# Cross-attention and quantised feed-forward: in tile 4, VectorE prepares a row of x behind the normalisation of o and the constants of weight chunk 7

## What was changed

VectorE's program for tile 4 gets another order. Before: `prepare_x(0)`, first half of the maxima of chunk 7, `invert_sums(4)`, second half of the maxima, `normalize_o(4)`, `scale_weights(7)`. After: the same without `prepare_x(0)`, which follows `scale_weights(7)`. No instruction is added or taken away, and no other engine's program changes.

```diff
                 first, *others = PREP_AT.get(t, (None,))
-                if first is not None:
+                if first is not None and t not in WQ_AT:
                     prepare_x(first)
...
                 chunk, *more_chunks = WQ_AT.get(t, (None,))
                 if chunk is not None:
                     weight_maxima(chunk, 0)
                 invert_sums(t)
                 if chunk is not None:
                     weight_maxima(chunk, 1)
                 normalize_o(t)
                 if chunk is not None:
                     scale_weights(chunk)
+                if first is not None and t in WQ_AT:
+                    prepare_x(first)
```

## The program it belongs to

```python
x = x + _L0_xattn_ref(_layernorm(x), ctx_1024, ctx_1024, bias, wq, wk, wv, wp, proj_b)   # 16 heads, 77 keys, D = 512
x = x + _L0_ffn_ref(_layernorm(x), w_fc, b_fc, w_proj, b_proj)
return x

def block_quant(v, m_bits, bk):                  # m_bits = 3, bk = 32, along the last dimension
    vb = v.reshape(*lead, K // bk, bk)
    amax = jnp.max(jnp.abs(vb), axis=-1, keepdims=True)
    e = jnp.floor(jnp.log2(jnp.maximum(amax, tiny)))
    scale = jnp.exp2(e - m_bits)
    return jnp.round(vb / scale) * scale         # then reshaped back

def lowprec_linear(x, w, b, m_bits, bk):
    return jnp.einsum('bsk,nk->bsn', block_quant(x), block_quant(w)) + b

def _L0_ffn_ref(x, ...):                         # 512 -> 2048 -> 512
    h = gelu(lowprec_linear(x, w_fc, b_fc), approximate=False)
    return lowprec_linear(h, w_proj, b_proj)
```

## Where the time went without the edit

| what | before |
|---|---|
| time, median of 3 runs (lowest to highest) | 199.56 us (199.0 to 211.61) |
| time of the profiled execution | 199.54 us |
| span of its slowest core (core 5), first to last instruction | 197.8 us |
| spans of the 8 cores | 195.7 to 197.8 us |
| TensorE matmul busy | 179.8 us (91%) |
| VectorE busy | 149.2 us (75%) |
| GpSimd busy | 133.8 us (68%) |
| ScalarE busy | 99.6 us (50%) |

### One profiled run, no edit

One profiled execution on the slowest core, in us unless ns is written; L12 is line 12 of the kernel. 1 busy time (PEld: TensorE's weight loads), 2 busy tenths in 40 slices (PEclk: granted clock), 3 DMA queues, 4 the chain that ended last, 5 costly groups with the idle time before them and its releaser, 6 DMA issues.

```text
span 197.8 us, 4077 instructions; the slowest of 8 cores (195.7 to 197.8 us)
## 1 busy us (share of the span) xinstructions
PE 179.8 (91%) x1092; PEld 125.7 (64%) x1092; DVE 149.2 (75%) x266; ACT 99.6 (50%) x253; POOL 133.8 (68%) x132
## 2 busy tenths in 40 slices
PE   5889959988979999997799899989989999999993
PEld 5879537866868798986588877754334444344451
DVE  1785898597695799978895945895989889877831
ACT  2047213558755375758576869334937345143040
POOL 6550555988995999999889345544489977936430
PEclk9999996999999999999999999999999999999999
DMA  5899999329999889997933700052228344293521
GB/s 151 206 300 346 319 292 302 118 57 255 265 190 332 300 203 231 256 297 180 173 63 64 45 0 2 0 56 53 55 55 100 61 108 89 80 111 96 159 106 55
DMA packets 42476, 30.31 MB, mean 153 GB/s; under 512 B 33678, under 2 KB 34775, under 8 KB 42455
## 3 DMA queue, kind: packets, MB, share of 16 engines
q1 hardware_dynamic: 42255, 30.00, 64.7%
q10 hardware_dynamic: 136, 0.03, 0.1%
q0 software_dynamic: 64, 0.03, 0.1%
HBM read 19.91 MB, written 2.12 MB: 111 GB/s over the span
## 4 chain that ended last, share of the span: by engine, by line
PE 49%; issue 15%; DVE 11%; POOL 8%; ACT 5%; DMA 5%; SPq 5%; DVEq 1%; ACTq 0%; POOLq 0%
PE psum L1047 12%; PE psum L1022 12%; POOL hid L388 6%; DMA x_all<-x 5%; PE psum L977 4%; SPq L253 3%; PE psum L966 2%; PE psum L937 2%; PE psum L934 2%; ACT prob L499 2%; PE psum L941 2%; POOL hq L391 2%; SPq L256 2%; PE psum L995 1%; PE psum L1000 1%
## 5 line engine op out<-in xcount | busy, mean ns | idle before, releaser
L466 POOL TENSOR_TENSOR hq<-hid,hmag 128x512 bf16<-128x512 f32 x24 | 24.8, 1047 | 18.7 <-DVE hid L796 18.7
L499 ACT ACTIVATE prob<-prob,nmx 128x77 f32<-128x77 f32 x128 | 34.0, 350 | 6.4 <-DVE nmx L688 6.4
L388 POOL TENSOR_TENSOR hid<-hid,hmag 128x1024 f32<-128x1024 f32 x16 | 30.6, 1914 | 6.1 <-DVE hmag L736 6.1
L391 POOL TENSOR_TENSOR hq<-hid,hmag 128x1024 bf16<-128x1024 f32 x16 | 30.7, 1917 | 2.6 <-POOL hid L388 0.5
L539 ACT ACTIVATE psum<-psum 128x512 f32<-128x512 f32 x32 | 18.4, 582 | 25.0 <-PE psum L1022 24.8
L1022 PE MATMUL psum<-wfc_t,xn 128*128 128x512 bf16 x128 | 30.3, 380 | 0.0
L1047 PE MATMUL psum<-wpj_t,prob 128*128 128x512 bf16 x128 | 29.1, 379 | 0.0
L977 PE MATMUL psum<-pairs 124*128 124x66 f32 (+1 forms) x160 | 20.8, 271 | 1.2 <-ACT pairs L507 1.1
L1047 PEld LDWEIGHTS psum<-wpj_t,prob 128*128 128x128 bf16 x128 | 12.5, 98 | 14.6
L977 PEld LDWEIGHTS psum<-pairs 124*128 124x128 f32 x160 | 19.5, 191 | 2.2 <-issue 2.0
L1022 PEld LDWEIGHTS psum<-wfc_t,xn 128*128 128x128 bf16 x128 | 11.5, 98 | 13.6 <-issue 2.3
(11 more groups left out here) (122 smaller groups left out, 354.2 us busy)
## 6 DMA issues: line engine op xcount, KB each, us to landing
bias_in<-bias SPq DMA_DIRECT2D x8, 616.0 KB, 6.3
hid<-w_fc SPq DMA_DIRECT2D x8, 512.0 KB, 10.3
hid<-w_proj SPq DMA_DIRECT2D x8, 512.0 KB, 4.9
x_all<-x SPq DMA_DIRECT2D x8, 256.0 KB, 7.4
out<-x_all SPq DMA_DIRECT2D x8, 256.0 KB, 2.3
wfc_t<-wk SPq DMA_DIRECT2D x1, 1024.0 KB, 9.6
wpj_t<-wq SPq DMA_DIRECT2D x2, 512.0 KB, 11.2
wfc_t<-wv SPq DMA_DIRECT2D x1, 1024.0 KB, 11.5
```

Of the source, the lines that this page charges most:

```text
L388: nc.gpsimd.tensor_tensor(w, w, magic, ALU.add).then_inc(wchunk_sum, 1)
L391: nc.gpsimd.tensor_tensor(by_block(hq[:, c % 2, half], NB // 2), w, magic, ALU.subtract).then_inc(wchunk_q, 1)
L466: nc.gpsimd.tensor_tensor(by_block(hq[:, t % 2, part], XB), by_block(hid_slot[t % 3][:, part], XB), spread(hmag[:, t % 2, k * XB:(k + 1) * ...
L499: last = nc.scalar.activation(part, part, ACT.Exp, bias=nmx[:, t % 2, h:h + 1])
```

## Timing with the edit

Slower: a run takes 0.79% more time than it did.

The kernel with the change took 201.56 us (median; 200.95 at best), the kernel before, timed beside it, 199.91 us. The ratio is 1.0079 with a 95% interval from 1.0052 to 1.0106: the medians differ by 1.65 us, beyond the scatter but within 2%.

What follows compares the result with a forecast made beforehand. VectorE was taken to set the pace in tile 4, with TensorE nearly full from tile 6 on. 199.56 us plus 0.7 for tile 6's later start, less a little slack, gave 200.1 us, range 198.6 to 201.2.

Steps and rivals of the forecast that it cites:

- GpSimd late, ScalarE waiting: Chunk 7 on GpSimd begins 2.2 us late; scales end about 110.8, so ScalarE's normalisation begins then instead of 110.06.
- The sum is 199.56 + 0.7: Tile 6 on TensorE begins about 0.7 us later; added to 199.56, less a little slack, this gives 200.1 us.
- The lead in tile 5: TensorE transposes o about 1.2 us earlier in tile 4; the tile behind keeps 0.8 to 1.1 us, lost before tile 6.
- the other side of the prediction: Chunk 7 faster on GpSimd or slack in ScalarE's wait: TensorE keeps about 0.9 us lead, 198.7 us; no separate chance given.
- The range: Whole kernel's time expected from 198.6 to 201.2 us, around 200.1; chance of staying within 2% 0.94.

## Afterwards

### Why the prediction was wrong

The main cause of the measured outcome (201.56 us against 199.91, ratio 1.0079) is a wait that moved from VectorE's side to GpSimd's. With the preparation of row 0 behind the constants of weight chunk 7, GpSimd, whose order stayed, waits 2.90 us for the row, begins chunk 7 about 1.9 us later, and makes the normalisation scales of the second pair of rows that much later. ScalarE waits 0.7 us for these, and TensorE, which needs ScalarE's next copy, idles 1.42 us instead of 0.59 in tile 6. Every core ends 0.6 us later for it (110.03 to 110.12 us against 109.40 to 109.59 before, from the start of ScalarE's normalisation of row 0, which leaves out what differs early, to the end; one core of the eight took 111.68). The rest of the 1.65 us is, as far as the runs show, a stretch at half clock that follows the longer idle time on some cores. Two runs show that this wait is the cause: with the change kept and the scales made between the halves of chunk 7, the loss was gone (ratio 0.9987, 0.9953 to 1.0020), and with the scales made 2.2 us later in the old kernel, VectorE's order untouched, a loss came without the change (1.0048, 1.0018 to 1.0078).

- **GpSimd late, ScalarE waiting: right.** The prediction had chunk 7 starting 2.2 us late and ScalarE's normalisation of row 2, which reads the scales, 0.7 us late; it was 1.9 us and 0.57 us. Most of the difference in the first lies on VectorE, which had both sets of constants done 0.2 us sooner: the pause of 0.53 us ahead of those of chunk 7 shrank to 0.17 us. The Trainium skill, "TensorE: Matmul & The Clock Gate", in the table at its head (row "Engine queue depth"), calls the queues of ScalarE, VectorE and GpSimd strictly first in, first out. The trace agrees for ScalarE: the copy that TensorE needed had its input from 109.1 us on and ran at 111.20, behind the waiting normalisation.
- **Right in direction, wrong in size: "The sum is 199.56 + 0.7".** The prediction let tile 6 begin 0.7 us later on TensorE, took off a little slack and added nothing else. The time went up by 1.65 us, not by 0.5. The step that failed is that the longer idle time of TensorE was taken to cost its own length and no more; the sum had no term for the clock. On core 6, which set the time of the profiled execution, the granted clock fell to 0.50 from about 113.7 to 117.1 us, two microseconds after the idle 1.42 us, and that core lost 1.6 us on top of the 0.6. The 0.50 is 1.2 GHz, the lower of its two levels. The Trainium skill, "TensorE: Matmul & The Clock Gate", Part 1, has only these two levels for TensorE's own gate. The trace agrees: this stretch shows no other (0.50 throughout, 1.00 before and after). With the change kept and this idle time filled by matrix products on constants, the ratio to the kernel before was 1.0026 (0.9998 to 1.0054) and no core had a low clock there.
- **How much of the 1.65 us the low clock makes up is not settled.** Unprofiled executions give only each core's mean clock. In the traces a core whose only low stretch is the one in tile 6 shows 0.989, one with a low stretch before 60 us besides 0.981 (0.980 is counted with it), one with only one early stretch 0.991, and one with two early stretches 0.982; so the mark hangs on a thousandth or two. By it, in the comparison that gave 1.0079, the slowest core had the low clock in tile 6 in four of the five executions counted (199.7 to 199.9 us). Taking 1.6 us from each marked core lowers the mean of the slowest cores from 199.74 to 198.64 us, an estimate of 1.1 us, which with the 0.6 us makes 1.7. Over all comparisons 8 of 100 cores of the change bear the mark, and 13 of 80 of the old kernel with the scales made later, against none of 460 cores of the three kernels without a long idle time there: the kernel before, the change with earlier scales and the change with the idle time filled (one core of the kernel before showed 0.988). But for the old kernel with later scales the same estimate is too high: 0.9 us of wait and 0.7 us for its marked cores would make 1.6 us, and its ratio of 1.0048 stands for 1.0 us, with 1.6 just outside the interval. And two later attempts to time the change beside the same change with the idle time filled left too few executions to tell them apart (201.24 and 200.34 us against 200.39 us). So the 0.6 us is shown on every core; that the low clock follows the longer idle time is well supported; its share in an average execution stays open.
- **The lead in tile 5: overrated.** The prediction gave TensorE 0.8 to 1.1 us of lead after the earlier transposition of o. The transposition did come 1.26 us earlier, but 1.02 us of it went into a new wait at the next transposition of probabilities, whose bank is freed by VectorE's residual (the addition of the projected attention to x); that still stands behind the row's preparation and so came hardly earlier. Some 0.26 us were left, and the change with the scales made early ends about that much sooner than the kernel before (109.2 us against 109.4 to 109.6, from the normalisation of row 0). The sum of 200.1 us did not use the lead. But this is why the other side of the prediction, 198.7 us with the lead kept, was out of reach: without ScalarE's wait the change is worth about a quarter of a microsecond by the traces.
- **The range.** It ended at 201.2 us, below the 201.56 measured. Of this miss 0.35 us is not the change: the kernel before took 199.91 us beside it and not the 199.56 that the sum began from. The difference, 1.65 us where 0.5 was forecast, is missed all the same; the upper end left room for a longer wait, not for a core at half the clock.

### What to carry to other kernels

When work on one engine is put behind other work, look at the order of the engine that it feeds: here GpSimd still took the row first, so the constants that now came first were of no use to it, and small scales behind two long passes became late. Follow the lead, too, to the next wait on the same engine, and ask which of its releasers moved and which did not. Where the slowest of several cores is the metric, an idle time of TensorE that grows on every core can cost one of them more than its length, so compare clock and span core by core before adding up waits.

### What the runs showed of the hardware

An idle time of 1.42 to 1.45 us on a TensorE that was busy for most of the time around it (16.88 of 19.50 us on core 6) was followed, about 2 us later, by a stretch at a granted clock of 0.50 on one of the eight cores of the change's first profile and on one of eight of the old kernel with the scales made later. It was not on the other seven of either, whose idle times were as long (1.35 to 1.45 us), nor on eight cores of the change in later profiles (1.33 to 1.43 us). In the kernel before, the idle 1.34 us ahead of the transposition of o in tile 4 was followed by no fall on any of the eight cores. So in these runs the length of a single idle time did not decide whether the clock fell; that it fell in tile 6 only in kernels with the longer one is what the traces show.
